# Leaving out the matmul ahead of each score tile in the first unit of self-attention

**Trace summary.** The page is one execution under the profiler, slowest core; times in us unless marked ns, Lnnn a source line. Parts: engine busy times, 40 slices in busy tenths (PEclk is TensorE's granted clock), DMA queues, the critical chain, the costliest instruction groups (busy, mean ns, idle before and its releaser), DMA issues. The chain is left out here.

```text
span 1462.1 us, 27322 instructions
## 1 busy us (share of the span) xinstructions
PE 1321.7 (90%) x10879; PEld 805.3 (55%) x10881; DVE 903.8 (62%) x2240; ACT 713.8 (49%) x1564; POOL 166.2 (11%) x220
## 2 busy tenths in 40 slices
PE   5899898889989989998999899988698999997998
PEld 4445464456544455545545554454345777774776
DVE  4568464754578657866676658764553777774333
ACT  2468322232258655865577547753233666662111
POOL 1213000100003220322032202320000000000000
PEclk9999899999999999999999999999797999998999
DMA  3100000200000000000000000001102000000000
GB/s 117 78 11 3 1 1 1 87 21 0 1 23 2 1 21 22 2 2 20 1 24 2 7 14 24 2 1 46 60 1 118 1 1 1 1 1 0 1 1 15
DMA packets 5454, 27.00 MB, mean 18 GB/s; under 512 B 656, under 2 KB 3024, under 8 KB 4560
## 3 DMA queue, kind: packets, MB, share of 16 engines
q1 hardware_dynamic: 5328, 25.26, 4.8%
HBM read 24.73 MB, written 0.52 MB: 17 GB/s over the span
## 5 line engine op out<-in xcount | busy, mean ns | idle before, releaser
L912 DVE TENSOR_REDUCE minus_max<-ps 128x2 f16<-128x1024 f32 (+2 forms) x320 | 252.5, 826 | 70.9 <-PE ps L902 70.5
L1336 ACT ACTIVATE scratch<-ps 128x512 f32<-128x512 f32 (+1 forms) x480 | 231.8, 535 | 63.9 <-PE ps L1231 57.9
L1310 POOL TENSOR_SCALAR_AFFINE_SELECT scratch<-scratch 128x512 f32<-128x512 f32 x160 | 99.9, 637 | 556.6 <-ACT scratch L1336 556.6
L1568 PEld LDWEIGHTS ps<-weights,hidden 128*128 128x128 f32 x1216 | 144.8, 193 | 28.9 <-issue 24.0
L1568 PE MATMUL ps<-weights,hidden 128*128 128x128 f32 x1216 | 145.3, 276 | 3.9 <-DVE hidden L1635 3.9
L1231 PE MATMUL ps<-stacks 32*128 32x512 f16 (+3 forms) x640 | 142.6, 301 | 0.2
L1245 PE MATMUL ps<-scratch,stacks 128*32 128x256 f32 (+2 forms) x1600 | 126.1, 395 | 0.0
L1635 DVE TENSOR_TENSOR hidden<-hidden,ps 128x512 f32<-128x512 f32 x88 | 60.3, 687 | 98.1 <-ACT hidden L1608 97.6
L1608 ACT ACTIVATE hidden<-ps 128x512 f32<-128x512 f32 x88 | 52.5, 596 | 135.3 <-PE ps L1547 135.3
L896 PE MATMUL ps<-stacks 32*128 32x128 f16 (+3 forms) x640 | 98.6, 305 | 5.0 <-DVE scratch L1057 4.1
L1231 PEld LDWEIGHTS ps<-stacks 32*128 32x128 f16 x640 | 44.9, 92 | 101.2 <-ACT scratch L1336 48.3
(11 more groups left out here) (299 smaller groups left out, 2281.6 us busy)
## 6 DMA issues: line engine op xcount, KB each, us to landing
weights<-in_l3f SPq DMA_DIRECT2D x1, 4184.0 KB, 12.7
weights<-in_l1f SPq DMA_DIRECT2D x1, 3076.0 KB, 10.0
weights<-in_l2b SPq DMA_DIRECT2D x4, 768.5 KB, 4.1
weights<-in_l2a SPq DMA_DIRECT2D x4, 707.5 KB, 4.1
weights<-in_l0f SPq DMA_DIRECT2D x1, 2756.0 KB, 9.1
weights<-in_l3x SPq DMA_DIRECT2D x1, 2126.0 KB, 7.9
weights<-in_l0x SPq DMA_DIRECT2D x1, 2114.0 KB, 10.3
weights<-in_l2f SPq DMA_DIRECT2D x1, 1616.5 KB, 6.7
```

The lines of the kernel that those rows point to most:

```text
L912: return core.nc.vector.tensor_reduce(core.minus_max[:, u % 2, i, first:first + HROWS + 1:HROWS], banks[:, :, 0:(i + 1) * P], AX.X, ALU.ma ...
L1310: nc.gpsimd.affine_select(diagonal, diagonal, pattern=[[0, HPC], [1, P]], compare_op=ALU.is_ge, fill=0.0, base=0, channel_multiplier=-1).t ...
L1336: nc.scalar.activation(core.head_probs[:, (u % 2) * HPC + k % HPC, at:at + w], ring_bank(place_of_tile(n))[:, 0:w], ACT.Exp, scale=float(H ...
L1568: last = nc.tensor.matmul(ps[:, 4 + h % 2, i * P:(i + 1) * P], core.hidden[:, h % 2, c, i * P:(i + 1) * P], down[:, e * n_chunks + c, :], ...
```

**Old kernel.**

- median of three runs: 1464.39 us
- time of the profiled execution, and its span: 1463.82 us, 1462.1 us
- PE, PEld busy: 1321.7 us (90%), 805.3 us (55%)
- DVE, ACT, POOL busy: 903.8 us (62%), 713.8 us (49%), 166.2 us (11%)
- granted TensorE clock, mean over the span: 0.974
- L365, the constant matmuls of `spin`: 132 of them, 95 to 97 ns each of weight load, median 379 ns each of matmul
- L1231, score tiles: 640 matmuls, 142.6 us
- L912, row maxima: 320 of them, 252.5 us

**Reference program.**

```python
x = x + _L0_ffn_ref(...)      # one causal self-attention
x = x + _L2_xattn_ref(...)    # four decoder layers, one in each
...
def sdpa(q, k, v, bias):      # bias is the causal mask, H = 16, hd = 8
    scale = q.shape[-1] ** (-0.5)
    s = jnp.einsum('bhqd,bhkd->bhqk', q, k) * scale + bias
    p = jax.nn.softmax(s, axis=-1)
    return jnp.einsum('bhqk,bhkd->bhqd', p, v)
```

**Change tried.** The one constant matmul ahead of each score tile of unit 0 is left out. The four constant matmuls ahead of the whole unit stay, as do those of other stages. The results don't depend on them.

```diff
@@ -1223,8 +1223,6 @@
                 if k == 0:
                     pe.wait_ge(*max_added.at(u + 1))
                 emptied(place_of_tile(n))
-                if u == 0:
-                    spin(core, 1, ring_bank(place_of_tile(n)))
                 for kt in PIECES[k // HPC][0]:
                     col, _ = PLACE[kt]
                     w = S - kt * P
```

**Outcome.** New time over old: 1.0176, so slower.

| | before | after |
|---|---|---|
| median | 1462.73 us (4 runs) | 1487.53 us (4 runs, 1482.89 to 1495.40) |
| ratio | | 1.0176, 95% interval 1.0124 to 1.0229 |
| profiled execution, span | 1463.82, 1462.1 us | 1490.26, 1488.5 us |
| granted TensorE clock, mean over the span | 0.974 | 0.946 |

A forecast was written before the change was run, and what follows sets the result against it. It followed VectorE's row maxima as the bound in unit 0 and TensorE in later units; 0.55 and 0.65 us make 1.2 us, five times 6 us: 1464.4 - 6 = 1458.4 us, range 1454 to 1466.

The forecast's parts named there:

- The direct saving: In unit 0 up to unit 1's first tile: 1.2 us less in each of five self-attentions, 6 us in all.
- in the shade of VectorE's row maxima: Unit 0: most of the constant matmuls' 20 us of TensorE over five self-attentions is hidden behind VectorE's row maxima.
- 0.55 as the maxima are joined earlier: Unit 0: VectorE's first group comes 0.33 us earlier and its 0.24 us gap vanishes, so the join starts about 0.55 us earlier.
- 0.65 behind the join: From the join to unit 1's first tile, 2.17 us: two constant matmuls there, 0.65 us, are saved whole.
- I hold it unlikely, since groups, tiles and join still fill most of unit 0: Unit 0: a fall of the granted clock is unlikely, as other work still fills most of the unit.
- strongest way to slower: TensorE idles in part of unit 0, the granted clock falls and hits unit 1; slower by over 0.5% has chance 0.14.
- The price of one fall: Per self-attention: one clock fall loses 1.6 us of full-speed time; one in each of five costs 8 us, giving 1466.5 us.
- two falls in each: Two clock falls in each of the five self-attentions would give 1474.5 us.
- Later units are bound by TensorE and only move forward: Units after the first tile of unit 1: TensorE bounds them, and they merely start earlier.

**Why the prediction was wrong.**

The main cause of the slower kernel is TensorE's granted clock. The matmuls taken out had no reader, but they kept the clock at 1.00. Without them it fell to half late in unit 0 of all five self-attentions, and stayed there for 10 to 31 us at a time, 92 us in all. There TensorE bounds the kernel: a unit that is low throughout takes 12.9 us, where units 2 to 6 took 7.88 and unit 1 8.63. The self-attentions grew by 27.8 us, the whole kernel by 25 us. It is shown by a run in which the 12 matmuls stayed in place with the same weight loads but streamed 32 columns instead of 512: the clock fell as well, in all five, and the kernel took 1481.55 us against 1463.23. With none ahead of the tiles but eight whole ones ahead of TensorE's waits for VectorE in unit 0, the clock held at 1.00 in all five and the kernel took 1459.07 us.

Point by point:

- **The direct saving, of the right kind, but not measured on its own.** The prediction said that most of the 20 us of TensorE's time lie in the shade of VectorE's row maxima and that 1.2 us of each self-attention come out: 0.55 as the maxima are joined earlier, 0.65 behind the join. In the changed kernel the join came 0.76 us earlier. VectorE began 0.21 us earlier and not 0.33, but from there to the join passed 0.55 us less (5.42 instead of 5.97), where 0.24 was expected. The half clock took 0.42 us of it back at once, so that 0.34 us show. With 6 of the 12 matmuls left, self-attentions in which the clock held were shorter by 1.07 us. What all twelve save at a clock of 1.00 was never seen, as the clock fell in every kernel that had none in unit 0.
- **The step that failed: "I hold it unlikely, since groups, tiles and join still fill most of unit 0".** They fill it in time, not in columns. The profile's busy share can't tell the two apart: with the narrow matmuls TensorE was shown busy throughout unit 0, and the clock fell. The tiles and groups of unit 0 work on 32 of the 128 rows each and stream up to 512 columns beside one another, the masks 32 to 128; a constant matmul fills all 128 rows for 512 columns. What tells here is that 480 fewer columns in each of the 12 matmuls sufficed for the fall; whether the rows count beside the columns wasn't tried. The prediction had the mechanism as its strongest way to slower and gave slower by over 0.5% a chance of 0.14.
- **The price of one fall, too small.** It was taken at 1.6 us, from a stretch in front of the first self-attention where the clock came back within 4 us. A fall here lasted 10 to 31 us. With 6 of the 12 left, the one self-attention in which it happened took 6.3 us more than the other four. Even two falls in each would have given 1474.5 us by the prediction's price, 13 us below what was measured. The low stretch that the price was read from, at 68 to 72 us of the kernel before, lay under matmuls of 512 columns on all 128 rows; a unit of self-attention has one of these, in its join. That this is the difference is shown from one side: 12 matmuls of 512 columns in a row ahead of unit 1 ended the low stretch in each of the five and left every unit from unit 2 on at 7.88 us. The same 12 spread over unit 1 did not do so surely: three low stretches were over within 3.4 to 6.8 us, and two lasted 20 and 41 us.
- **"Later units are bound by TensorE and only move forward", wrong for the same reason.** Bound by TensorE they were, and so they were the ones that paid: units 1 and 2, in one case unit 3, lost 29.5 us, that is 27.8 and five times 0.34.

The Trainium skill, "TensorE: Matmul & The Clock Gate", section "A second HAM failure mode: psum-queue depth-cycling" (HAM is that page's name for what grants the clock), tells of a kernel in which micro-idles between groups of matmuls let the clock swing between its two levels. The changed kernel looks like that, with idle times of 0.41 to 0.49 us in unit 0. But with the 12 matmuls in place and 32 columns wide the profile shows no such idle times and the clock fell; and with 6 of the 12 left there was one of 0.37 us in each unit 0, and the clock held in four of five. So here it isn't the idle times by themselves.

The Trainium skill, "TensorE: Matmul & The Clock Gate", Part 1, "The HAM clock gate", has sustained busy time bring the clock back. The trace agrees for 12 matmuls of 512 columns in a row, under which the clock came back in all five self-attentions, and not for the units: in the changed kernel TensorE was shown busy for 24.00 of 24 us at 0.50 in the third self-attention. Where they differ, the measurement decides: what the profile calls busy is not all that the clock asks for.

**What to carry to other kernels.**

A matmul that nobody reads may be what holds the clock. Before taking it out, look at what TensorE streams without it, not at its busy share, and price a fall by the units that follow: if they are made of small matmuls (narrow ones, or ones on 32 rows) and bound by TensorE, the clock may stay at half for several of them. When such matmuls are worth trimming, take some out or move them into TensorE's waits, and look at the granted clock of each stretch: with half of them the time stayed level here, though the clock fell once; with eight placed ahead of the waits the clock held in all five self-attentions, and each was 0.34 us shorter.

**What the runs showed that was not expected.**

- The same code runs steadily at either level. In the kernel before, units 2 to 6 run at 1.00 without any constant matmul, with TensorE shown busy for 3.87 to 4.00 of 4 us; in the changed kernel such units at 0.50 are shown busy for 4.00 of 4 us, and the clock stayed low for up to 31 us, in the kernel with 12 matmuls spread over unit 1 for 41 us.
- The runs scatter unevenly, and why was not shown. The four runs of the changed kernel lay within 12.5 us, those with the row of 12 within 0.8 us. It isn't the falls in the self-attentions alone: the ten runs with eight matmuls ahead of the waits lay within 13.1 us, and in the profiled one of them the clock held in all five. Outside the self-attentions, where all these kernels have the same code, some low stretches come in one profiled execution and not in another.
- Half clock doesn't double a unit's time: 12.9 against 7.88 us is a factor of 1.64. ScalarE's copy takes 0.60 us at either level, for one; how the rest divides wasn't worked out.
